# A feed-forward phase whose intermediate product goes back to its PSUM bank instead of to SBUF

**Profiler page.** One profiled execution on the slowest core, in us unless ns is written; L12 is line 12 of the kernel. 1 busy time (PEld: TensorE's weight loads), 2 busy tenths in 40 slices (PEclk: granted clock), 3 DMA queues, 4 the chain that ended last, 5 costly groups with the idle time before them and its releaser, 6 DMA issues.

```text
span 2814.3 us, 48768 instructions
## 1 busy us (share of the span) xinstructions
PE 2586.7 (92%) x13025; PEld 1862.8 (66%) x13120; DVE 1937.4 (69%) x3742; ACT 1816.8 (65%) x4597; POOL 1199.5 (43%) x1275
## 2 busy tenths in 40 slices
PE   3899999999999999679999999999999999999998
PEld 2566656666666666457777777777777777777776
DVE  4666666666666665486786686687677668668667
ACT  2666666666666667376675675676566567567566
POOL 3333333333333333044454464454445445446445
PEclk8999999999999999799999999999999999999999
DMA  3111111222211111343132122212213212221222
GB/s 104 24 61 60 60 60 60 65 66 64 64 60 60 60 45 59 103 120 99 38 98 83 53 82 83 80 48 90 80 40 94 83 46 89 83 68 63 87 67 58
DMA packets 99807, 197.67 MB, mean 70 GB/s; under 512 B 10928, under 2 KB 10928, under 8 KB 99568
## 3 DMA queue, kind: packets, MB, share of 16 engines
q1 hardware_dynamic: 94576, 179.29, 19.4%
q0 software_dynamic: 5120, 17.31, 2.8%
HBM read 128.89 MB, written 34.08 MB: 58 GB/s over the span
## 4 chain that ended last, share of the span: by engine, by line
issue 28%; POOL 26%; DVE 2%; PE 1%; ACT 1%; POOLq 1%; DMA 0%; SPq 0%; DVEq 0%; ACTq 0%
POOL t_lo L1127 24%; POOL sh_lo L1127 1%; DVE t L1494 1%; DVE t L1487 1%; POOLq L1125 0%; DVE f_lo L1512 0%; DMA x<-h 0%; ACT x L1286 0%; PE fwork L1142 0%; PE fwork L1143 0%; PE fwork L1144 0%; DMA w_rows<-wT 0%; PE fwork L1166 0%; DVE fxT_lo L1433 0%; PE ps_u L1142 0%
## 5 line engine op out<-in xcount | busy, mean ns | idle before, releaser
L1127 POOL TENSOR_TENSOR t_lo<-t,t_hi 128x512 fp32r<-128x512 f32 x512 | 738.2, 1452 | 469.8 <-ACT t_hi L1341 469.5
L1494 DVE TENSOR_TENSOR t<-t,w_all 128x512 f32<-128x512 f32 x512 | 605.5, 1183 | 35.7 <-DMA w_all<-w_rows 7.7
L377 POOL TENSOR_TENSOR probs<-probs,inv 128x512 f32<-128x512 f32 x256 | 265.0, 1041 | 626.8 <-DVE inv L774 626.6
L1487 DVE TENSOR_TENSOR t<-ps_u,square 128x512 f32<-128x512 f32 x544 | 372.3, 684 | 207.0 <-PE ps_u L1144 125.5
L599 ACT ACTIVATE probs<-ps_s,nmax 128x128 f32<-128x128 f32 x1024 | 362.5, 370 | 222.6 <-DVE nmax L769 222.6
L1341 ACT ACTIVATE t_hi<-t 128x512 fp32r<-128x512 f32 x512 | 320.6, 626 | 249.4 <-DVE t L1494 246.9
L1324 ACT ACTIVATE square<-ps_g 128x512 f32<-128x512 f32 x544 | 316.3, 581 | 91.3 <-PE ps_g L1144 89.3
L1328 ACT ACTIVATE square<-square 128x512 f32<-128x512 f32 x544 | 344.0, 632 | 17.3
L488 PE MATMUL ps_s<-k_diag,qT 128*128 128x512 f32 x512 | 263.9, 597 | 7.8 <-DVE qT L745 1.1
L1142 PE MATMUL ps_y<-t_hi,f_hi 128*128 128x512 f32 x512 | 227.3, 444 | 40.2 <-POOL t_lo L1127 39.3
L769 DVE TENSOR_REDUCE nmax<-ps_s 128x4 f32<-128x512 f32 x256 | 176.1, 688 | 102.2 <-PE ps_s L488 100.7
(11 more groups left out here) (195 smaller groups left out, 5449.4 us busy)
## 6 DMA issues: line engine op xcount, KB each, us to landing
w_all<-w_rows SPq DMA_DIRECT2D x256, 256.0 KB, 3.2
res_next<-h SPq DMA_DIRECT2D x64, 256.0 KB, 2.3
res<-res_next SPq DMA_DIRECT2D x64, 256.0 KB, 2.3
h<-res SPq DMA_DIRECT2D x64, 256.0 KB, 2.0
x<-h SPq DMA_DIRECT2D x16, 1024.0 KB, 6.0
fres<-h SPq DMA_DIRECT2D x16, 1024.0 KB, 7.6
out<-fres SPq DMA_DIRECT2D x64, 256.0 KB, 2.2
fres<-in_w_ffn SPq DMA_DIRECT2D x14, 512.0 KB, 3.7
```

Source lines behind the costliest of these rows:

```text
L377: pool.tensor_tensor(probs[:, s % 4, :, :], probs[:, s % 4, :, :], inv[:, s % 4, :].rearrange("p (h o) -> p h o", o=1).to_broadcast([P, HP ...
L1127: pool.tensor_tensor(lo, t[:, t_slot(j), :], hi.bitcast(F32), ALU.subtract).then_inc(t_lo_done, 1)
L1487: dve.tensor_tensor(t[:, t_slot(j), :], ps_u[:, j % 2, :], square[:, j % 2, :], ALU.mult).then_inc(t1_done, 1)
L1494: dve.tensor_tensor(t[:, t_slot(j), :], t[:, t_slot(j), :], w_all[:, e % 2, :], ALU.mult).then_inc(t_done, 1)
```

**Timings so far.**

- time, median of 3 runs: 2818.55 us
- profiled execution: 2816.09 us, its span 2814.3 us
- PE busy: 2586.7 us (92%)
- VectorE busy: 1937.4 us (69%)
- ScalarE busy: 1816.8 us (65%)
- GpSimd busy: 1199.5 us (43%)
- granted TensorE clock, mean: 0.989

**Computes.**

```python
def ffn(x, sw1, swg, sw2, rw1, rwg, rw2, Wg, Wdown, Wup, biases):
    x2 = x.reshape(-1, 512)
    shared = x2 @ sw1.T * square(relu(x2 @ swg.T)) @ sw2.T
    xl = x2 @ Wdown.T
    probas = sigmoid(x2 @ Wg.T)
    _, idx = top_k(probas + biases, 8)
    p = take_along_axis(probas, idx, -1)
    p = p / p.sum(-1, keepdims=True) * 2.5
    w_dense = zeros((T, 16)).at[arange(T)[:, None], idx].add(p)
    acc = 0
    for e in range(16):
        ye = xl @ rw1[e].T * square(relu(xl @ rwg[e].T)) @ rw2[e].T
        acc = acc + w_dense[:, e:e + 1] * ye
    return shared + acc @ Wup.T
```

**Patch.**

`ps_u` has three banks in place of two. For the expert units `linear` writes its product over the bank that it read, and `weigh` reads it from there and writes the slot of `t`; so the wait for a free slot moves from `linear` to `weigh`. A bank is now free once `weigh` has read it, which TensorE waits for (`u_left`). The shared units still write `t` from `linear`.

```diff
+U_BANKS = 3
...
-        ps_u = pb("ps_u", [P, 2, TOK], F32)
+        ps_u = pb("ps_u", [P, U_BANKS, TOK], F32)
...
+        def u_bank(j):
+            return 1 - j if j < HC else (j - HC + 1) % U_BANKS
+
+        def u_left(engine, g, j):
+            n = j - HC
+            if n < 0:
+                at_least(engine, t_done, UNITS * (g - 1) + UNITS - 2 - j + 1)
+            elif n == 0:
+                engine.wait_ge(t1_done, ALL_UNITS * g + 1)
+            elif n == 1:
+                at_least(engine, t_done, UNITS * g)
+            elif n == 2:
+                engine.wait_ge(t1_done, ALL_UNITS * g + 2)
+            else:
+                engine.wait_ge(t_done, UNITS * g + n - U_BANKS + 1)
...
             def first_products(g, n):
                 e, j = divmod(n, HC)
-                b = (HC + n) % 2
-                for bank, col, sem_free, sem_full in ((ps_g, HID, relu_done, g_full),
-                                                      (ps_u, 0, t1_done, u_full)):
-                    pe.wait_ge(sem_free, ALL_UNITS * g + HC + n - 1)
-                    split_matmul(bank[:, b, :], wts(F_EXP + e * E_COLS + col + j * P, P),
-                                 (xl_hi[:, :], xl_lo[:, :]), True, True).then_inc(sem_full, 1)
+                xl = xl_hi[:, :], xl_lo[:, :]
+                pe.wait_ge(relu_done, ALL_UNITS * g + HC + n - 1)
+                split_matmul(ps_g[:, (HC + n) % 2, :], wts(F_EXP + e * E_COLS + HID + j * P, P),
+                             xl, True, True).then_inc(g_full, 1)
+                u_left(pe, g, HC + n)
+                split_matmul(ps_u[:, u_bank(HC + n), :], wts(F_EXP + e * E_COLS + j * P, P),
+                             xl, True, True).then_inc(u_full, 1)
...
             def linear(g, j):
                 n = ALL_UNITS * g + j
                 dve.wait_ge(square_done, n + 1)
                 dve.wait_ge(u_full, n + 1)
-                at_least(dve, t_lo_done, t_slot_left(g, j))
-                dve.tensor_tensor(t[:, t_slot(j), :], ps_u[:, j % 2, :], square[:, j % 2, :],
-                                  ALU.mult).then_inc(t1_done, 1)
+                product = ps_u[:, u_bank(j), :]
+                if j < HC:
+                    at_least(dve, t_lo_done, t_slot_left(g, j))
+                    dst = t[:, t_slot(j), :]
+                else:
+                    dst = product
+                dve.tensor_tensor(dst, product, square[:, j % 2, :], ALU.mult).then_inc(t1_done, 1)
 
             def weigh(g, j):
                 dve.wait_ge(t1_done, ALL_UNITS * g + j + 1)
                 e = (j - HC) // HC
                 dve.wait_ge(w_spread[e % 2], 16 * ((EXPERTS // 2) * g + e // 2 + 1))
-                dve.tensor_tensor(t[:, t_slot(j), :], t[:, t_slot(j), :], w_all[:, e % 2, :],
+                at_least(dve, t_lo_done, t_slot_left(g, j))
+                dve.tensor_tensor(t[:, t_slot(j), :], ps_u[:, u_bank(j), :], w_all[:, e % 2, :],
                                   ALU.mult).then_inc(t_done, 1)
```

More of the change, by code:

```diff
@@ L1195, in shared @@
                 n = ALL_UNITS * g + j
[L1196 to L1202, removed]
+                at_least(pe, relu_done, n - 1)
+                for m in range(DC):
+                    mm = split_matmul(ps_g[:, j % 2, :], wts(F_SG + m * HID + j * P, P), xs(m),
+                                      m == 0, m == DC - 1)
+                mm.then_inc(g_full, 1)
+                u_left(pe, g, j)
+                for m in range(DC):
+                    mm = split_matmul(ps_u[:, u_bank(j), :], wts(F_S1 + m * HID + j * P, P), xs(m),
+                                      m == 0, m == DC - 1)
+                mm.then_inc(u_full, 1)
             def first_products(g, n):
                 e, j = divmod(n, HC)
-                b = (HC + n) % 2
-                for bank, col, sem_free, sem_full in ((ps_g, HID, relu_done, g_full),
-                                                      (ps_u, 0, t1_done, u_full)):
-                    pe.wait_ge(sem_free, ALL_UNITS * g + HC + n - 1)
-                    split_matmul(bank[:, b, :], wts(F_EXP + e * E_COLS + col + j * P, P),
-                                 (xl_hi[:, :], xl_lo[:, :]), True, True).then_inc(sem_full, 1)
+                xl = xl_hi[:, :], xl_lo[:, :]
[5 more added lines that the diff above has]
+                             xl, True, True).then_inc(u_full, 1)
             def second_product(g, n):
```

**Effect.** The edit saved 3.6% of the run time.

| | before | after |
|---|---|---|
| time, median | 2818.09 us (4 runs, 2815.9 to 2821.38) | 2716.76 us (4 runs, 2715.72 to 2718.25) |
| ratio, 95% interval | | 0.964 (0.9623 to 0.9657) |
| profiled span | 2814.3 us | 2715.9 us |
| VectorE busy | 1937.4 us | 1724.4 us |
| GpSimd busy | 1199.5 us | 1126.7 us |

A forecast was written before the change was run, and what follows sets the result against it. The prediction took TensorE, held up by its feeders in the feed-forward phase, to set the pace. Half of the 134 us bound on its losses, 67 us, off the 2818.09 us before gave 2751 us, between 2715 and 2790.

The forecast's parts named there:

- TensorE waits for its feeders, VectorE nearly full: Feed-forward phase: TensorE sets the pace where fed, 22 weight loads in 5 us; VectorE is busy 4.83 of those 5.
- The weighing at about 690 ns, the product into PSUM at about 700: VectorE per feed-forward unit: 1.39 us in place of 1.87, 246 us less busy time over 512 units.
- A bound of 134 us for what TensorE loses, half of it to be had: 67 us: Feed-forward weight loads: waits of 86.1 us for t_lo and 59.2 for ps_u, less about 40 ns free in each.
- The wait on the third bank costs nothing: TensorE's wait for the weighing of unit n-3, done before the product of n-2 it waited for until now: no cost.
- The way to the slower side: VectorE: weighing stays 1188 ns, first product rises to 1.2 us, 2.4 us a unit, kernel about 2950 us; slower given 0.06.

**Why the prediction was right in its direction and too small in its size.**

The main cause of the 101 us: in the kernel before, VectorE's weighing read two operands from SBUF, and whenever it overlapped GpSimd's `t_lo`, the later of the two was held until the earlier had ended. Reading one operand from PSUM ends that. The weighing fell from 1188 to 691 ns and `t_lo` from 1451 to 1298, and TensorE was hardly kept waiting. It is shown by cutting GpSimd's pass to 64 of 512 columns: the weighing then took 698 ns with both operands still in SBUF, and the kernels before and after stood at 2706.8 and 2695.4 us, 11 us apart in place of 101. The cut also takes about 1 us off the chain that feeds TensorE, so the 11 us alone don't prove the share; with the changed kernel's two passes drawn out by hand to their mean lengths of before, 80 of the 101 us came back.

The rule on the interference is in the Trainium skill, SBUF — State Buffer, section "Who interferes with whom": a VectorE instruction with two SBUF inputs contends with a GpSimd instruction that reads SBUF, and one with at most one SBUF input, outside the 2-port perf modes, does not. Its section "SBUF: two separate sides" adds that whichever starts first has the shared pair of ports for the whole instruction and the other blocks fully. The trace agrees: 691 to 1828 ns with two SBUF inputs, 690 to 695 with one, and the long ones are those that began while GpSimd's pass was running.

- *TensorE waits for its feeders, VectorE nearly full.* Right. It was fed 19 weight loads in 5 us around the Newton steps and has 23 there now. TensorE did the same instructions at the same clock in 98 us less.
- *The weighing at about 690 ns, the product into PSUM at about 700.* Right in both numbers (691 and 698), wrong in the reason. I read 1188 ns as the price of two SBUF operands. It was a mean over 691 to 1828 ns, made by GpSimd, and so I didn't see that GpSimd's pass would also become shorter, by 153 ns, on the same chain. The spread of the durations would have told it ahead of the result. VectorE's busy time fell by 213 us, where I had 246; the busy time counts records that overlap once.
- *A bound of 134 us for what TensorE loses, half of it to be had: 67 us.* This is the term that was mis-sized: it was 101, so that the 2716.8 us lie only 1.8 us above the lower end of the stated range, and that they lie in it is partly luck. The bound was nearly drained, for the waits of the weight loads went from 145.3 to 12.3 us. These 133 us of waits gave 101 us of time; why not more isn't shown. I expected waits for `t_lo` to stay, at the start of a turn for the length of the chain and later for ScalarE. The chain got shorter at two places: an added VectorE product of 492 ns in the changed kernel gave back 53 us, and 592 ns together with a `t_lo` drawn out to 1.44 us gave back 80. Only the start of the turn still runs slowly (15 loads in 5 us); where ScalarE was busy for 4.94 of 5 us, TensorE still had 23 loads.
- *The wait on the third bank costs nothing.* Nearly: 6.9 us of waits for it are left. With two banks and the write-back the kernel took 2732.5 us, so the bank is a needed part worth 16 us. With the third bank and no write-back it took 2816.65 us: the 59.2 us of waits for `ps_u` that I had counted into the bound vanished, and the waits for `t_lo` grew in their place (from 86.1 to 103.2 us for the weight loads, from 37.9 to 59.8 for the matmuls). The two waits were two faces of one shortage, and giving either its own saving would have been wrong.
- *The way to the slower side*, that 1188 ns belong to the pass whatever it reads and the write to PSUM costs 1.2 us, did not come: the weighing took 691 ns, and the write to PSUM costs some 10 ns (698 against 685 to 691).

What stays open: 21 of the 101 us, which both engines' mean durations of before, rebuilt without a collision, did not bring back. The unevenness of the collision and the third bank are both candidates.

**What to carry to other kernels.**

When an instruction's mean is far above what its size takes elsewhere, look at the shortest and the longest of it, and at what another engine did during the long ones, before putting the mean down to the form. If VectorE and GpSimd work side by side, give VectorE an operand in PSUM where a bank is free, and count the saving on both engines. And a wait for a buffer is a promise only if nothing behind that buffer is short: here a bank alone took 59 us of waits away and gave no time.

**What the runs showed of the hardware.**

- The collision costs the later engine nearly all that is left of the earlier one's pass. The held weighings ended 0.55 us after GpSimd's pass, twice in a row, where an unhindered one takes 0.69; so some 0.14 us of the instruction had gone by ahead of the block.
- It goes both ways: GpSimd's pass of 1.30 us took up to 1.85 when the weighing was there first. Such a pass ended 1.16 us after the weighing (the median of 178), so it too had some 0.14 us behind it by then.
- VectorE multiplying in place in PSUM, 512 fp32 columns: 698 ns. That is within 10 ns of the same product written to SBUF (691). The Trainium skill, VectorE: DVE Perf Modes, section "The TRN2 errata — SBUF-src ops pay a fixed extra latency per instruction", states 691 ns as measured for an fp32 `tensor_tensor` add of 512 elements; the trace has it for the multiplication, 691 ns unhindered with both operands in SBUF and 691 with one in PSUM.
- GpSimd's `tensor_tensor` took 323 ns for 64 columns, 740 for 256 and 1298 for 512. An estimate from these three: about 2.2 ns a column and some 180 ns besides.
